# Embedding in whole rows, and roots and row scaling of the weights on GpSimd, in a fused transformer layer

### What is the reference?

```python
def cond(x, emb):                                  # adaptive norm and attention, 16 heads of 16
    scale, shift = split(emb @ W_emb + b_emb)
    xn = x * rsqrt(mean(x * x) + 1e-6) * g_norm * (1 + scale) + shift
    q, k, v = heads(xn @ W_qkv)
    q, k = rms(q) * g_q, rms(k) * g_k
    o = softmax(q @ k.T / 4) @ v
    return o + o @ W_out

def ffn(r):                                        # r is the residual
    h1 = r * rsqrt(mean(r * r) + 1e-6) * ln1_w     # causal attention with Wq, Wk, Wv, Wo
    attn = causal_attention(h1) @ Wo.T
    h = r * rsqrt(mean(r * r) + 1e-6) * ln2_w
    gate = silu(h @ W_in.T + 0.1 * tanh(attn @ A) * (h @ A) @ B)
    return r + (gate * (h @ W_up.T)) @ W_down.T

out = x + ffn(cond(x, cond_2048))
```

### What does the change do?

- The embedding weights and the conditioning are one load of whole rows (two neighbouring rows for each partition) into kp[0]. Before, they were two loads of column ranges into th and gu. x of block 0 goes to ScalarE's DMA queue. The loads of in0 and in1 no longer wait for the embedding's matmuls.
- x_rms and r_rms are two instructions on GpSimd (add epsilon; power of -0.5). a_rms stays on VectorE.
- A new step, "weigh", on GpSimd scales the raw rows of qka, in and up in place. "hi" is then a plain copy, and "lo" a plain difference. The "lo" steps of qka0 and qka1 go from VectorE to GpSimd.
- x_scale and x_shift have a semaphore for each half of a block. The order of the other steps on each engine stays.

```diff
-LOADS = ["emb_s", "emb_t", "consts", "w_qk0", "w_qk1", "w_v", "wout", "wo_a", "wv", "qka",
+LOADS = ["emb", "consts", "w_qk0", "w_qk1", "w_v", "wout", "wo_a", "wv", "qka",
          "in0", "in1", "up0", "up1", "down0", "down1", "b0"]
 
+WEIGHED = ("qka0", "qka1", "in0", "in1", "up0", "up1")
+
 SPLITS = ["qka0", "qka1", "in0", "in1", "up0", "up1", "down0", "down1", "b0"]
-
...
 
 SP_ORDER = [
-    ("load", "x0"), ("load", "emb_s"), ("load", "w_qk0"), ("load", "w_qk1"), ("load", "up1"), ("load", "w_v"), ("load", "qka"), ("load", "wout"), ("load", "wo_a"),
+    ("load", "emb"), ("load", "w_qk0"), ("load", "w_qk1"), ("load", "up1"), ("load", "w_v"), ("load", "qka"), ("load", "wout"), ("load", "wo_a"),
...
 ACT_ORDER = [
-    ("load", "emb_t"), ("load", "consts"), ("load", "x1"), ("x_square", 0), ("x_square", 1), ("a_square0", 0), ("hi", "up1"), ("a_square1", 0), ("hi", "qka0"),
+    ("load", "x0"), ("load", "consts"), ("load", "x1"), ("x_square", 0), ("x_square", 1), ("a_square0", 0), ("hi", "up1"), ("a_square1", 0), ("hi", "qka0"),
...
 DVE_ORDER = [
-    ("x_rms_0", 0), ("x_rms_1", 0), ("x_rms_2", 0), ("x_rms_3", 0), ("x_rms_4", 0), ("x_rms_5", 0), ("x_rms_6", 0),
-    ("shift_cols", 0), ("g_col", 0), ("x_rms_7", 0), ("cols", 0), ("x_norm0", 0), ("x_norm1", 0), ("scale_cols", 0),
-    ("x_scale0", 0), ("x_shift0", 0), ("x_scale1", 0), ("x_rms_0", 1), ("v_ones", 0), ("head_masks", 0),
-    ("x_rms_1", 1), ("x_rms_2", 1), ("x_rms_3", 1), ("x_shift1", 0), ("x_rms_4", 1), ("x_rms_5", 1), ("x_rms_6", 1),
-    ("masks", 0), ("x_rms_7", 1), ("x_norm0", 1), ("x_norm1", 1), ("x_scale0", 1), ("x_scale1", 1), ("a_sum0", 0),
+    ("shift_cols", 0), ("g_col", 0), ("cols", 0), ("x_norm0", 0), ("x_norm1", 0), ("scale_cols", 0),
+    ("x_scale0", 0), ("x_shift0", 0), ("x_scale1", 0), ("v_ones", 0), ("head_masks", 0),
+    ("x_shift1", 0), ("masks", 0), ("x_norm0", 1), ("x_norm1", 1), ("x_scale0", 1), ("x_scale1", 1), ("a_sum0", 0),
     ("a_sum1", 0), ("a_rms_0", 0), ("a_rms_1", 0), ("a_rms_2", 0), ("a_rms_3", 0), ("own", 0), ("a_rms_4", 0),
     ("a_rms_5", 0), ("a_rms_6", 0), ("a_rms_7", 0), ("a_scale0", 0), ("a_scale1", 0), ("a_sum1", 1), ("a_sum0", 1),
-    ("lo", "qka0"), ("a_rms_0", 1), ("a_rms_1", 1), ("a_rms_2", 1), ("mblk", 0), ("a_rms_3", 1), ("a_rms_4", 1),
+     ("a_rms_0", 1), ("a_rms_1", 1), ("a_rms_2", 1), ("mblk", 0), ("a_rms_3", 1), ("a_rms_4", 1),
     ("a_rms_5", 1), ("a_rms_6", 1), ("a_rms_7", 1), ("a_scale0", 1), ("a_scale1", 1), ("a_max1", 0), ("a_max0", 0),
     ("a_heads1", 1), ("a_flip0", 0), ("a_flip1", 0), ("a_max0", 1), ("a_out0", 0), ("a_max1", 1), ("a_back0", 0),
-    ("a_out1", 0), ("a_back1", 0), ("a_flip1", 1), ("a_flip0", 1), ("lo", "qka1"), ("r_rms_0", 0), ("r_rms_1", 0),
-    ("a_out0", 1), ("r_rms_2", 0), ("r_rms_3", 0), ("a_back0", 1), ("r_rms_4", 0), ("a_out1", 1), ("r_rms_5", 0),
-    ("r_rms_6", 0), ("a_back1", 1), ("r_rms_7", 0), ("r_norm1", 0), ("r_norm0", 0), ("v2_lo", 0), ("r_lo", 0),
-    ("r_rms_0", 1), ("r_rms_1", 1), ("r_rms_2", 1), ("r_rms_3", 1), ("r_rms_4", 1), ("r_rms_5", 1), ("r_rms_6", 1),
-    ("r_rms_7", 1), ("r_add", 0), ("lo", "in1"), ("hi", "b0"), ("b_q_out", 0), ("r_lo", 1), ("r_add", 1),
+    ("a_out1", 0), ("a_back1", 0), ("a_flip1", 1), ("a_flip0", 1),  ("a_out0", 1), ("a_back0", 1), ("a_out1", 1), ("a_back1", 1), ("r_norm1", 0), ("r_norm0", 0), ("v2_lo", 0), ("r_lo", 0),
+    ("r_add", 0), ("lo", "in1"), ("hi", "b0"), ("b_q_out", 0), ("r_lo", 1), ("r_add", 1),
...
 POOL_ORDER = [
-    ("mt_zero", 0), ("warm_zero", 0), ("x_shift0", 1), ("x_shift1", 1), ("lo", "up0"), ("lo", "up1"), ("lo", "in0"),
+    ("mt_zero", 0), ("warm_zero", 0), ("half", 0), ("x_rms", 0), ("x_rms", 1), ("weigh", "up1"), ("weigh", "qka0"), ("x_shift0", 1), ("x_shift1", 1),
+    ("lo", "up1"), ("lo", "qka0"), ("weigh", "up0"), ("weigh", "qka1"), ("lo", "up0"), ("lo", "qka1"), ("weigh", "in0"), ("weigh", "in1"), ("r_rms", 0), ("r_rms", 1),
+    ("lo", "in0"),
     ("b_weigh1", 0), ("b_weigh0", 0), ("lo", "down0"), ("hi", "down1"), ("f_lo0", 0), ("b_weigh1", 1),
     ("b_weigh0", 1), ("lo", "down1"), ("f_lo1", 0), ("f_lo3", 0), ("f_lo2", 0), ("f_lo0", 1), ("f_lo1", 1),
     ("f_lo2", 1),
...
-        w_shift_cond = flat_th[:, 0:KT * (D + B)].rearrange("p (k n) -> p k n", k=KT)
-        w_emb = [flat_gu[:, 0:KT * D].rearrange("p (k n) -> p k n", k=KT), w_shift_cond[:, :, 0:D]]
-        condT = w_shift_cond[:, :, D:D + B]
+        emb = kp[0][:, 0:KT * (2 * D + B)].rearrange("p (k n) -> p k n", k=KT)
+        w_emb = [emb[:, :, 0:D], emb[:, :, D:2 * D]]
+        condT = emb[:, :, 2 * D:2 * D + B]
...
+        def root(eng, name, n, dst, src):
+
+            eng.tensor_scalar(src, src, EPS, None, ALU.add).then_inc(root_eps, 1)
+            eng.wait_ge(once["half"], 1)
+            eng.wait_ge(root_eps, NB * (name == "r_rms") + n + 1)
+            eng.tensor_tensor(dst, src, minus_half[:, :], ALU.pow).then_inc(done[name][n], 1)
+
...
+            elif name == "x_rms":
+                after(eng, "x_square", n)
+                root(eng, name, n, rrx[n][:, :], ssx[n][:, :])
+            elif name == "r_rms":
+                after(eng, "r_square", n)
+                root(eng, name, n, rr[n][:, :], ssr[n][:, :])
...
+            elif name == "half":
+                eng.memset(minus_half[:, :], -0.5).then_inc(once[name], 1)
...
-                eng.wait_ge(split[n], 2 if n in SCALED_FIRST else 1)
+                eng.wait_ge(split[n], 2 if n in WEIGHED else 1)
                 if n == "b0":
                     eng.tensor_tensor(b3[64:64 + R, :], raw_of[n][64:64 + R, :], raw(b3[64:64 + R, :]),
                                       ALU.subtract).then_inc(split[n], 1)
                     return
-                for st, hi_ap, lo_ap, scale in split_parts(n):
-                    if isinstance(scale, float) or n in SCALED_FIRST:
-                        ins = eng.tensor_tensor(lo_ap, st, raw(hi_ap), ALU.subtract)
-                    else:
-                        ins = eng.scalar_tensor_tensor(out=lo_ap, in0=st, scalar=scale, in1=raw(hi_ap),
-                                                       op0=ALU.mult, op1=ALU.subtract)
+                for st, hi_ap, lo_ap, _ in split_parts(n):
+                    ins = eng.tensor_tensor(lo_ap, st, raw(hi_ap), ALU.subtract)
                 ins.then_inc(split[n], 1)
+
+        def weigh_rows(eng, name):
+
+            eng.wait_ge(loaded[load_of(name)], 16)
+            eng.wait_ge(loaded["consts"], 16)
+            if name[:3] == "qka":
+                eng.wait_ge(once["cols"], 1)
+            for st, _, _, scale in split_parts(name):
+                ins = eng.tensor_scalar(st, st, scale, None, ALU.mult)
+            ins.then_inc(split[name], 1)
...
-                eng.wait_ge(loaded[load_of(n)], 16)
-                if n[:3] == "qka":
-                    eng.wait_ge(once["cols"], 1)
-                if n[:2] in ("in", "up"):
-                    eng.wait_ge(loaded["consts"], 16)
+                if n in WEIGHED:
+                    eng.wait_ge(split[n], 1)
+                else:
+                    eng.wait_ge(loaded[load_of(n)], 16)
                 if n == "b0":
                     scaled(eng, b3[:, :], raw_of[n]).then_inc(split[n], 1)
                     return True
-                for st, hi_ap, _, scale in split_parts(n):
-                    if n in SCALED_FIRST:
-                        scaled(eng, st, st, scale).then_inc(split[n], 1)
-                        eng.wait_ge(split[n], 1)
-                        scale = 1.0
-                    ins = scaled(eng, hi_ap, st, None if isinstance(scale, float) else scale)
+                for st, hi_ap, _, _ in split_parts(n):
+                    ins = scaled(eng, hi_ap, st)
                 ins.then_inc(split[n], 1)
             elif name[:6] == "x_norm":
                 after(eng, "x_rms", n)
...
-            if name in ("in0", "in1"):
-                queue.wait_ge(once["emb_scale"], 1)
-            if name == "in0":
-                queue.wait_ge(once["emb_shift"], 1)
             before = {"down0": ["qka0", "qka1"], "down1": ["up1"], "b0": ["up0"]}
             for held in before.get(name, []):
-                queue.wait_ge(split[held], 3 if held in SCALED_FIRST else 2)
+                queue.wait_ge(split[held], 3 if held in WEIGHED else 2)
             src, dst = {
                 "x0": (xv[0], xa[0][:, :, :]),
                 "x1": (xv[1], xa[1][:, :, :]),
-                "emb_s": (emb_in[:, 0:D].rearrange("(k p) n -> p k n", p=P), w_emb[0]),
-                "emb_t": (emb_in[:, D:2 * D + B].rearrange("(k p) n -> p k n", p=P), w_shift_cond),
+                "emb": (emb_in.rearrange("(p k) n -> p k n", k=KT), emb),
                 "consts": (consts_d, consts[:, :]),
                 "w_qk0": (w_qkv[0:P, 0:2 * D], wqk[:, 0, :]),
                 "w_qk1": (w_qkv[P:2 * P, 0:2 * D], wqk[:, 1, :]),
```

(44 more changed lines are left out.)

### Where does the old version spend its time?

One profiled execution on the slowest core, in us unless ns is written; L12 is line 12 of the kernel. 1 busy time (PEld: TensorE's weight loads), 2 busy tenths in 40 slices (PEclk: granted clock), 3 DMA queues, 4 the chain that ended last, 5 costly groups with the idle time before them and its releaser, 6 DMA issues.

```text
span 103.1 us, 2624 instructions; the slowest of 8 cores (98.4 to 103.1 us)
## 1 busy us (share of the span) xinstructions
PE 92.2 (89%) x1046; PEld 75.7 (73%) x1046; DVE 65.1 (63%) x176; ACT 48.6 (47%) x104; POOL 28.1 (27%) x26
## 2 busy tenths in 40 slices
PE   4978999999796793949999999999999999999990
PEld 3767515639484563629969957999999999999990
DVE  0047557989899899939457679389866061452841
ACT  1330039989999959353596952455200343120000
POOL 3000000400049300000004750856981350540500
PEclk9996559999999999755899999999999999999999
DMA  1989999730000500940001210212000000011002
GB/s 10 201 228 290 318 305 340 246 152 2 0 6 3 159 0 8 260 146 0 0 36 72 62 40 6 102 50 58 0 0 6 3 0 6 0 45 56 0 0 102
DMA packets 6779, 8.56 MB, mean 83 GB/s; under 512 B 656, under 2 KB 5392, under 8 KB 6768
## 3 DMA queue, kind: packets, MB, share of 16 engines
q1 hardware_dynamic: 6080, 7.77, 24.6%
q10 hardware_dynamic: 688, 0.63, 2.5%
HBM read 7.35 MB, written 1.05 MB: 81 GB/s over the span
## 4 chain that ended last, share of the span: by engine, by line
PE 59%; DVE 22%; DMA 11%; issue 4%; ACT 1%; ACTq 1%; DVEq 0%
PE b_banks L521 14%; PE gate_up_banks L521 11%; DMA xa<-in_x 11%; PE down_bank L761 6%; PE x_bank L761 5%; PE a_banks L521 3%; DVE mx L847 2%; PE x_bank L514 2%; DVE ss L937 2%; PE a_banks L577 2%; PE down_bank L514 2%; DVE tok L955 2%; PE a_banks L508 2%; DVE nw L835 2%; DVE wqkv_lo L355 2%
## 5 line engine op out<-in xcount | busy, mean ns | idle before, releaser
L344 POOL TENSOR_TENSOR gl<-gu,gh 128x512 fp32r<-128x512 f32 x7 | 9.0, 1286 | 15.6 <-ACT gh L362 9.9
L353 POOL TENSOR_TENSOR win_lo<-th,win_hi 128x1024 fp32r<-128x1024 f32 x1 | 2.4, 2381 | 21.2 <-ACT win_hi L362 21.2
L353 POOL TENSOR_TENSOR wup_lo<-stage,wup_hi 128x1024 fp32r<-128x1024 f32 x2 | 4.8, 2394 | 10.2 <-ACT wup_hi L362 10.2
L546 PE MATMUL gate_up_banks<-warm_in 128*128 128x256 bf16 x30 | 5.9, 372 | 1.5 <-POOL warm_in L1014 1.5
L809 ACT ACTIVATE th<-b_banks 128x512 f32<-128x512 f32 x4 | 2.4, 600 | 8.3 <-PE b_banks L741 8.3
L362 ACT ACTIVATE kp<-a_banks,kmask 128x256 f32<-128x256 f32 (+1 forms) x12 | 5.9, 571 | 0.8 <-PE a_banks L521 0.8
L988 DVE SCALAR_TENSOR_TENSOR th<-th,gate_up_banks 128x512 f32<-128x512 f32 x4 | 2.7, 687 | 5.3 <-ACT th L809 5.3
L353 POOL TENSOR_TENSOR wdn_lo<-stage,wdn_hi 128x1024 fp32r<-128x1024 f32 x2 | 4.8, 2423 | 4.2 <-DVE wdn_hi L364 4.2
L546 PEld LDWEIGHTS gate_up_banks<-warm_in 128*128 128x128 bf16 x30 | 4.0, 137 | 2.7 <-POOL warm_in L1014 1.5
L577 PE MATMUL a_banks<-wqk,xm 128*128 128x512 f32 x8 | 5.8, 860 | 0.2 <-DVE xm L325 0.2
L325 POOL TENSOR_TENSOR xm<-xm,shiftT 128x256 f32<-128x256 f32 x2 | 1.2, 614 | 17.0 <-DVE xm L927 17.0
(11 more groups left out here) (242 smaller groups left out, 325.7 us busy)
## 6 DMA issues: line engine op xcount, KB each, us to landing
stage<-in_w_upT SPq DMA_DIRECT2D x2, 512.0 KB, 11.9
stage<-in_w_downT SPq DMA_DIRECT2D x2, 512.0 KB, 5.6
stage<-in_qka SPq DMA_DIRECT2D x1, 528.0 KB, 12.5
wqk<-in_w_qkv SPq DMA_DIRECT2D x2, 256.0 KB, 9.4
th<-in_w_inT SPq DMA_DIRECT2D x1, 512.0 KB, 12.4
gu<-in_w_inT SPq DMA_DIRECT2D x1, 512.0 KB, 11.5
kept<-vs SPq DMA_DIRECT2D x2, 256.0 KB, 2.6
vj<-kept SPq DMA_DIRECT2D x16, 32.0 KB, 1.8
```

Of the source, the lines that this page charges most:

```text
L344: eng.tensor_tensor(gl[:, c % 2], gu[:, c % 2], raw(gh[:, c % 2]), ALU.subtract).then_inc(f_lo[c % 2], 1)
L353: ins = eng.tensor_tensor(lo_ap, st, raw(hi_ap), ALU.subtract)
L546: pe.matmul(GUb[:, 0, 0:256], warm_in[:, 0:P], warm_in[:, :], start=True, stop=True)
```

### How fast was the old version?

| | before |
|---|---|
| time, median of 3 (range) | 104.54 us (104.35 to 105.05) |
| span of the profiled execution (slowest core) | 103.1 us |
| spans of the 8 cores | 98.4 to 103.1 us |
| TensorE busy | 92.2 us (89%) |
| VectorE busy | 65.1 us (63%) |
| ScalarE busy | 48.6 us (47%) |
| GpSimd busy | 28.1 us (27%) |
| chain that ended last | TensorE 59%, VectorE 22%, DMA 11% |

### What happened to the run time?

The kernel now needs 5.9% more time.

| | before | changed |
|---|---|---|
| time, median (range) | 104.80 us (104.35 to 105.48, 4 runs) | 110.59 us (109.63 to 112.67, 4 runs) |
| ratio, 95% interval | | 1.059 (1.047 to 1.071), slower |
| span of the profiled execution (slowest core) | 103.1 us | 108.5 us |
| median span of the 8 cores | 100.35 us | 106.95 us |
| busy: TensorE, VectorE, ScalarE, GpSimd | 92.2, 65.1, 48.6, 28.1 us | 92.7, 64.2, 43.8, 50.5 us |

The account below looks back on a forecast made before the run. VectorE's chain of waits was taken to bound the kernel from about 18 to 42 us, then TensorE. Gains of 2.9 and 0.3 us less 0.2 us of waits made 3.0 us, so 101.5 us, range 99.6 to 104.2 us.

Parts of the forecast that it names:

- step "lo" of qka0: Rounding step on VectorE's list, said to stand in the chain of waits; removing it was worth about 0.95 us.
- put where it idled: Six weighings and two more "lo" steps, 7 to 12 us, in GpSimd's idle time; 0.2 us taken off for waits.
- three pieces of VectorE's list: Two "lo" steps (qka0, qka1) and the residual's root leave VectorE ahead of 42.28 us, together worth 2.9 us.
- step "lo" of qka1: Rounding step on VectorE's list, said to stand in the chain of waits; removing it was worth 0.91 us.
- residual's root: Eight VectorE steps from 39.33 us, between the last outputs of block 1; said to hold up about 1.0 us.
- Weighings: Row scalings on GpSimd, each forecast between the copy's 1.04 us and the difference's 2.39 us for 1024 columns.
- embedding's larger packets: Embedding load at the start, counted with block 1's root of x as a gain of 0.3 us together.
- root of x: Block 1's wait between squares and norm, 2.5 us; two GpSimd instructions should take under 1 us, part of 0.3 us gain.
- The strongest way to the other side: Weighings at 2.39 us put residual's root or block 1's shift 3 to 4 us late: 105.8 us; slower chance 0.08.

### Why was the prediction wrong?

**The main cause.** I forecast 101.5 us, and the kernel went from 104.8 to 110.6 us. Work on GpSimd now runs at the same moment as VectorE's small steps for the reciprocal root of q and k of block 0, and such a step then stands still until GpSimd's instruction ends (a row scaling, or weighing, lets go earlier). On the slowest core a step that takes 0.20 us took 2.28 us beneath a GpSimd difference of 2.36 us. On the median core the root went from 2.7 to 6.7 us, and everything behind it moved with it. The GpSimd difference of 2.36 us is the step "lo" of up1, work that GpSimd had before as well: the change turned the order of the steps "lo" of up0 and up1 around, and brought this one forward from about 32 us to 21 us. On the slowest core it accounts for 2.1 of the 4 us; the work moved to GpSimd, the step "lo" of qka0 and a row scaling, accounts for 1.7 us. Two additions put on GpSimd at that place in the kernel before, for which nothing waits, made the root 5.8 us and the kernel 107.8 us. The same two additions 15 us later cost nothing (103.8 us). A wait that holds the changed kernel's GpSimd back until the root is done brought the root to 2.9 us and the kernel from 110.6 to 107.0 us.

The Trainium skill states the rule on its page "SBUF — State Buffer", in the section "SBUF: two separate sides": VectorE and GpSimd share a pair of ports, which is "an exclusive lock, not a bandwidth split". Under "Who interferes with whom" in that section it says that a VectorE instruction in a two-port mode contends with GpSimd, that one with two inputs in SBUF contends with a GpSimd instruction that reads SBUF, and that one with at most one SBUF input outside those modes does not. The traces agree for GpSimd's additions and differences: VectorE's steps of 0.2 us ended within 0.1 us of them, and the maxima, scalings and transposes of 0.42 to 0.69 us were not touched. The same page of the Trainium skill says that the pair is held for the whole instruction. For row scaling the measurement says otherwise: it took 2.85 us and let VectorE go after 1.2 us. The measurement decides.

**The step that failed: the work on GpSimd was "put where it idled" and charged with 0.2 us of waits.** I counted what left VectorE's list, expected each microsecond of it to come off the end, and priced the work on GpSimd only as GpSimd's own time. What it does to VectorE's instructions beside it was in no term of the sum, and it cost 4.0 us at the root of q and k alone. That idle time was no free time: VectorE's chain is critical in the first part of the kernel, and at that place it is made of small steps on SBUF. With the row scaling back on ScalarE, the steps "lo" of qka0 and qka1 back on VectorE and the order of up0 and up1 turned back, the kernel was as fast as before (ratio 1.001, 0.997 to 1.005), though both roots and the new loads stayed. With that part alone put into the kernel before, it was 6.1% slower (110.2 us).

**Terms of the sum that were mis-sized.** The forecast gain of 2.9 us for three pieces of VectorE's list was read from the chain of waits, and a chain passes through whatever fills the engine.

- The step "lo" of qka1, taken as 0.91 us, filled a gap. On the slowest core before, the next reciprocal began 1.19 us after the transposes ended (38.42 to 39.61 us). After, with that step gone, it began 1.16 us after them (45.66 to 46.82 us), now with a wait for TensorE's output. The piece was worth 0.03 us.
- The residual's root, taken as 1.0 us, was spread between the outputs of block 1 in the same way. From the first reciprocal to the end of the last transpose it was 2.62 us before and 2.28 us after. It was worth 0.3 us.
- The step "lo" of qka0, taken as 0.95 us, did leave the stretch: from the scaling of block 0 to that of block 1 the median over the cores fell from 5.7 to 5.1 us. The first scores of block 0 did not come sooner for it: on most cores they started 5.2 us behind the scaling of block 0 before and after.
- Weighings: I took 1.04 to 2.39 us for 1024 columns. They took 2.85 to 3.01 us, where ScalarE had taken 1.14 us for the same scaling. The six of them and two more steps "lo" were forecast at 7 to 12 us. By the prices assumed, four pieces of 1024 columns and four of 528 come to 14.5 us at the upper end, and they took about 19 us.
- The embedding's larger packets were to gain a part of 0.3 us. No run shows such a gain; with the new loads x came later. In the three kernels with the new loads x of block 0 was there at 6.8 to 7.2 us and x of block 1 at 13.3 to 13.5 us, as medians over the cores; in the five with the old loads at 4.8 to 5.3 us and 11.0 to 11.8 us. The first product of q and k began 1.1 us later. The embedding became one load, and the load of block 0's x moved to ScalarE's queue in the same edit. Which of the two delayed x no run here separates.

**What was right.** The root of x is short on GpSimd: 1.1 us to the end of the power, against the "under 1 us" forecast, and block 1's norm began 1.4 us sooner behind its squares. That this gives next to nothing at the end was also forecast, as TensorE is still in block 0's products. GpSimd came to the residual's root in time: it ended 0.14 us after the last transpose of block 1 that VectorE had ahead of the norm, and VectorE waited 0.18 us for it.

**The strongest way to the other side** was named as "GpSimd runs late": the residual's root, or block 1's shift behind the row scalings, would come too late, and the kernel would take 105.8 us. GpSimd was at fault, but mainly by holding VectorE: started 2 us later, it made the kernel 3.6 us faster. It was late as well, for one of the two steps named. TensorE waited 0.9 to 2.2 us for block 1's shift, hidden behind the longer root. In the kernel with the later start this wait came to the surface: TensorE began that product 2.4 us later than in the kernel before, the first scores came 2.7 us later, and the kernel still took 107.0 us, above the 105.8 us of this rival. How much of that the late shift cost by itself was not tried.

**TensorE's clock follows, it does not lead.** TensorE had been waiting 3 us for the root, and on three of the eight cores its granted clock then fell. The window of the slowest core after in which it was low (us, busy of each engine with counts, granted clock, DMA share, GB/s); from 35 to 42 us it was 1.00 again:

```profile
27.40:35.00 7.60, 6.75 (x24) 5.72 (x24) 5.90 (x16) 4.63 (x11) 3.27 (x5) 0.55 0.01 3
```

At 0.55 (between the levels of 1.2 and 2.4 GHz, nearly all at the lower) the eight products of v of block 1 took 3.56 us instead of 1.89 us, and the first scores of block 0 came 7.6 us behind its scaling instead of 5.2 us. That is 2.4 us on the slowest core. But a core whose clock was 1.000 throughout still took 106.3 us after, and one with 1.000 took 100.3 us before. So most of the loss needs no clock.

**What stays open.** The root starts 1.8 us later than before. The loads give 0.6 us of it without any weighing. The rest comes with the weighing part, which alone gave 0.9 us; there the norm of block 1 ended 1.7 us later, and in the changed kernel its scalings took 1.47 instead of 0.61 us beneath a weighing. In the changed kernel ScalarE also waited 1.0 to 2.4 us for the weighing of up1 before its copy, which stands ahead of the second square of block 0; on four of the eight cores VectorE then waited 0.3 to 0.9 us for that square. The parts of the change meet here: the weighing of up1 stands behind the root of x of block 1 in GpSimd's list and began at 14.7 to 16.7 us, against 11.9 to 13.9 us with the weighing part alone, where TensorE waited at most 0.2 us for block 1's shift. How these add up to 1.8 us was not tried apart. Nor was the turned order of the steps "lo" of up0 and up1 tried by itself, or which of the two kinds of GpSimd work, weighing or rounding, is worth more in the changed kernel.

### What carries over to other kernels?

Before giving work to an idle GpSimd, or bringing its work forward, look at what VectorE does in that same stretch: if it is a chain of small instructions on SBUF, one GpSimd instruction of 2 us can make a step of 0.2 us ten times as long, while the maxima, scalings out of the product banks and transposes of this kernel ran beside it undisturbed. Look also at what stands behind the new work in GpSimd's own list. A piece of an engine's list that stands in the chain is worth only the time by which the next wait moves. Look for the wait that would end last without it before it goes into the sum. And a busy time that hardly falls when many instructions were taken away says that those that remain became longer.

### What did the runs show of the hardware that was not expected?

- A row scaling of 128x1024 on GpSimd (TENSOR_SCALAR with a column of scales) took 2.85 us, more than a difference of two tiles (2.36 us) and nearly three times a plain rounding copy (1.04 us), yet it held VectorE for only 1.2 us.
- An addition of a 128x1024 tile to itself took 1.89 us there, and the difference of two tiles 2.36 us.
- A power of -0.5 on 128x2 elements takes 0.72 us on GpSimd, the addition of epsilon ahead of it 0.22 us, against eight steps of 0.12 to 0.17 us on VectorE.
